# Query and key parts written straight into the rows of the attention stacks, without a stop in DRAM

**Profile.** The page is one execution under the profiler, slowest core; times in us unless marked ns, Lnnn a source line. Parts: engine busy times, 40 slices in busy tenths (PEclk is TensorE's granted clock), DMA queues, the critical chain, the costliest instruction groups (busy, mean ns, idle before and its releaser), DMA issues.

```text
span 1183.4 us, 16030 instructions
## 1 busy us (share of the span) xinstructions
PE 976.8 (83%) x5874; PEld 580.8 (49%) x5878; DVE 769.4 (65%) x1764; ACT 387.7 (33%) x766; POOL 295.7 (25%) x314
## 2 busy tenths in 40 slices
PE   6767999999978677635736689999999999896778
PEld 3332344465745455313414554554644447584667
DVE  6784688434289899899789772423432214898786
ACT  2213577612135334413424341361212302413121
POOL 2420000101034243243023343112332322360520
PEclk9865599999989797766868788999999999998889
DMA  8686400001864445400170266112101140450001
GB/s 277 95 135 131 63 2 3 1 1 51 127 178 81 80 82 118 78 3 2 41 122 2 67 163 115 37 38 82 37 0 54 36 86 2 155 106 3 0 1 36
DMA packets 88064, 79.58 MB, mean 67 GB/s; under 512 B 8968, under 2 KB 86448, under 8 KB 87729
## 3 DMA queue, kind: packets, MB, share of 16 engines
q1 hardware_dynamic: 87986, 78.56, 31.1%
HBM read 62.41 MB, written 15.60 MB: 66 GB/s over the span
## 4 chain that ended last, share of the span: by engine, by line
PE 59%; DVE 26%; DMA 5%; issue 4%; ACT 3%; POOL 2%; SPq 1%; DVEq 0%; POOLq 0%; ACTq 0%
PE bank L562 54%; DVE negm L1406 5%; PE bank L690 1%; DMA stkA<-scrq 1%; DMA stkA<-nm 1%; SPq L1988 1%; PE bank L576 1%; ACT E L1126 1%; DMA stkB<-nm 1%; DVE nm L1426 1%; DVE mxs L1569 1%; DVE stkB L1800 1%; DVE hr L1327 1%; DVE nmb L1424 1%; DVE tmp L1375 1%
## 5 line engine op out<-in xcount | busy, mean ns | idle before, releaser
L1406 DVE TENSOR_REDUCE negm<-bank 128x2 f32<-128x512 f32 (+1 forms) x256 | 162.9, 684 | 45.3 <-PE bank L562 43.9
L1126 ACT ACTIVATE E<-bank 128x512 f32<-128x512 f32 x256 | 140.8, 600 | 118.6 <-PE bank L562 116.9
L562 PE MATMUL bank<-hT,wB 128*128 128x512 f32 x272 | 126.0, 605 | 0.0
L1886 POOL TENSOR_TENSOR rstd<-ve,mhalf 128x2 f32<-128x2 f32 x48 | 35.1, 733 | 334.0 <-DVE ve L1319 333.9
L562 PE MATMUL bank<-stkA 96*128 96x128 bf16 (+5 forms) x768 | 94.8, 276 | 24.4 <-DMA stkA<-nm 13.9
L562 PE MATMUL bank<-E,vaug 128*32 128x128 f32 (+1 forms) x1536 | 98.8, 349 | 15.5 <-ACT E L1126 14.4
L562 PEld LDWEIGHTS bank<-stkA 96*128 96x128 bf16 (+5 forms) x768 | 62.2, 109 | 69.2 <-issue 32.4
L562 PE MATMUL bank<-stkB 96*128 96x128 bf16 (+5 forms) x768 | 83.8, 249 | 13.3 <-DMA stkB<-nm 5.2
L562 PEld LDWEIGHTS bank<-hT,wB 128*128 128x128 f32 x272 | 51.6, 194 | 60.1 <-issue 59.3
L562 PEld LDWEIGHTS bank<-stkB 96*128 96x128 bf16 (+5 forms) x768 | 58.2, 103 | 46.4 <-issue 21.7
L562 PE MATMUL bank<-wB 128*128 128x512 f32 x168 | 75.8, 594 | 0.0
(11 more groups left out here) (302 smaller groups left out, 1848.3 us busy)
## 6 DMA issues: line engine op xcount, KB each, us to landing
scrq<-parts SPq DMA_DIRECT2D x20, 384.0 KB, 2.6
scrk<-parts SPq DMA_DIRECT2D x16, 384.0 KB, 2.8
wB<-in_l_w SPq DMA_DIRECT2D x28, 128.0 KB, 2.3
wB<-in_l_b SPq DMA_DIRECT2D x28, 128.0 KB, 2.4
stkA<-scrq SPq DMA_DIRECT2D x4, 768.0 KB, 8.2
stkA<-scrk SPq DMA_DIRECT2D x6, 512.0 KB, 9.9
stkB<-scrq SPq DMA_DIRECT2D x4, 768.0 KB, 8.5
stkB<-scrk SPq DMA_DIRECT2D x6, 512.0 KB, 9.7
```

Of the source, the lines that this page charges most:

```text
L562: return e.matmul(out, lhsT, rhs, start=start, stop=stop, skip_group_check=True)
L1126: e.activation(eb[:, :], banks.buf(("cols", L, b, u))[:, :], ACT.Exp, scale=8 ** -0.5 if L == "L0x" else 0.25).then_inc(*inc("exp", L, b, u))
L1406: e.tensor_reduce(ng[:, o:o + hp], banks.buf(("rows", L, b, u))[:, :].rearrange("p (h s) -> p h s", h=hp), AX, ALU.max, negate=True).then_ ...
L1886: e.tensor_tensor(rstd[:, 2 * p:2 * p + 2], ve[:, 2 * p:2 * p + 2], mhalf[:, 2 * p:2 * p + 2], ALU.pow).then_inc(*inc("rstd", L, p))
```

**Timings so far.**

| | before |
|---|---|
| median of 3 runs (lowest to highest) | 1189.93 us (1183.33 to 1199.56) |
| profiled execution: own time / span | 1185.27 us / 1183.4 us |
| TensorE matmul busy | 976.8 us (83%) |
| VectorE / ScalarE / GpSimd busy | 769.4 / 387.7 / 295.7 us |
| mean granted TensorE clock | 0.889 |
| chain that ended last, by engine | PE 59%, DVE 26%, DMA 5%, issue 4% |
| read from DRAM / written to DRAM | 62.41 / 15.60 MB |

**Computes.**

```python
# layer 1's attention; the other softmax attentions have the same core
q = (x @ Wq.T).reshape(B, S, H, Dh).transpose(0, 2, 1, 3)
k = (x @ Wk.T).reshape(B, S, H, Dh).transpose(0, 2, 1, 3)
v = (x @ Wv.T).reshape(B, S, H, Dh).transpose(0, 2, 1, 3)
scores = jnp.einsum('bhqd,bhkd->bhqk', q, k) / math.sqrt(Dh)
...
attn = jax.nn.softmax(scores, axis=-1)
out = jnp.einsum('bhqk,bhkd->bhqd', attn, v)
```

**Change tried.** Every part now goes by transfers within SBUF from its buffer into the rows of the stack: two or three transfers for part 0, two or one for parts 1 and 2, six in all for each projected block of up to 128 features and 512 tokens. Those of part 0 are issued once part 0 is there, before parts 1 and 2. Only layer 1's cross-attention keys keep the way through DRAM. The separate units `stack0`, and `stack` other than for those keys, are gone, and the list of turns is written again without them. The score matmuls wait for the transfers of the parts. The core of the diff:

```diff
-Q_RUNS = ((0, 0, 3), (3, 0, 2), (5, 0, 1))
 K_RUNS = ((0, 0, 1), (1, 0, 1), (2, 0, 2), (4, 1, 2))
+SLOTS = {"q": ((0, 3, 5), (1, 4), (2,)), "k": ((0, 1, 2), (3, 4), (5,))}
...
-    stack = {k: [[("stack", L, k, hf)]] for k in "qk"}
+    stack = {k: [[("stack", L, k, hf)]] if (L, k) == ("L1x", "k") else [] for k in "qk"}
...
+        def rows_of(key, slot):
+
+            L, kind, hf = key[0], key[1], key[2] // 2 if key[0] == "L0x" else key[2]
+            first, n, heads = 16 * slot, 16, 4
+            if L == "L0x":
+                first, n, heads = 64 * (key[2] % 2) + 8 * slot, 8, H
+            elif (L, kind) != ("L3", "k"):
+                first, n, heads = 16 * slot + 8 * key[3], 8, H
+            to = (QS if kind == "q" else KS)[hf]
+            return to[first:first + n, 0:heads, :]
...
-                w.wait_ge(*at("stack", "L0x", "k", p))
-                w.wait_ge(*at("stack", "L0x", "q", p))
+                w.wait_ge(*at("part", "L0x", "k", p))
+                w.wait_ge(*at("part", "L0x", "q", p))
...
-            def sp1(*key):
-                n, bcol, dst = split_of(key)
-                w.wait_ge(*at("part2", *key))
-                put(dst, P.buf(key)[0:n, :, :], "part", *key, sem=f"d_part{P.index(key)}")
-                P.done(key, "part", *key)
...
-            def stack0(kind, p):
-                hf, r0 = p // 2, 64 * (p % 2)
-                src = scr[kind + "0"].rearrange("p (f t) -> p f t", t=2048)
-                w.wait_ge(*at("part", "L0x", kind, p))
-                if kind == "q":
-                    w.wait_ge(*at("down", "L0", 2 * hf + 1))
-                for s, q, n in Q_RUNS if kind == "q" else K_RUNS:
-                    put((QS if kind == "q" else KS)[hf][r0 + 8 * s:r0 + 8 * (s + n), :, :],
-                        src[q:q + n, :, p * 512:p * 512 + 512].rearrange("p (d h) t -> (p d) h t", h=H),
-                        "stack", "L0x", kind, p)
...
+            def put_part(key, part):
+                n = split_of(key)[0]
+                for slot in SLOTS[key[1]][part]:
+                    put(rows_of(key, slot), P.buf(key)[0:n, part, :], "part", *key, sem=f"d_part{P.index(key)}")
+
+            def sp0(*key):
+                if through_dram(key):
+                    return
+                room(key)
+                w.wait_ge(*at("part0", *key))
+                put_part(key, 0)
+
+            def sp1(*key):
+                w.wait_ge(*at("part1", *key))
...
+                    put_part(key, 1)
+                    w.wait_ge(*at("part2", *key))
+                    put_part(key, 2)
+                P.done(key, "part", *key)
```

More of the change, by code:

```diff
@@ L226, in half @@
     steps += [split(("L0x", "k", p)) for p in ps] + [[("xbias", "L0", b) for b in bs]]
-    steps += [[("stack0", "k", p)] for p in ps] + [[("l0v", b)] for b in bs] + [[("down", "L0", p)] for p in ps]
+    steps += [[("l0v", b)] for b in bs] + [[("down", "L0", p)] for p in ps]
     out["L0"] = steps
-    steps = layernorm("L0x", ps, lambda p: [[("l0q", p)], split(("L0x", "q", p)), [("stack0", "q", p), ("mrow", p)]])
+    steps = layernorm("L0x", ps, lambda p: [[("l0q", p)], split(("L0x", "q", p)), [("mrow", p)]])
     out["L0x"] = steps + attention("L0x", bs)
@@ L320 @@
 TURNS = """
[L321 to L355, removed]
@@ L356 @@
-b4 b1 B1 b4 b1 B1 b1 b4 b3 B3 b1 B1 w2 w5 B2 b4 b3 b4 b4 W1 b3 b3 b3 b1 b4 b1 B2 W2 b1 b4 B1 W1 b1 b4 b1 W1 B1 b4 B1
-W1 B1 b1 B4 b2 b4 B1 b4 W1 B1 b1 b1 b1 b1 B2 b2 A1 B2 b1 b4 b1 B1 b2 b2 b3 A1 B1 W1 B4 b1 B1 b1 B2 b1 b2 B1 b2 B2 b1
-b2 B6 b1 b2 B4 A2 B3 A1 B2 b1 A1 B3 A2 B6 A4 B1 b1 B2 A4
+W6 w6 w6 w6 W3 A3 a1 B1 W2 B1 W1 A3 a1 A3 a1 a2 a2 a2 a2 a2 a2 A1 a1 a1 a1 A2 W1 A1 W1 B1 b4 A2 B1 b4 A1 B2 A2 B2 b4
+B1 b3 b3 b3 b1 b2 b2 b2 b2 A1 B7 W1 A1 a3 a3 a3 a3 a3 a3 a3 a3 A1 a2 a2 a2 a2 a2 a2 a2 a2 a2 a2 A1 a3 a3 a3 a3 a1 a3
@@ new lines @@
+A1 a3 B1 A1 B1 b2 b1 B1 a4 B3 A1 a4 A1 a1 a4 a1 a4 A1 a1 a1 a3 A1 a1 a1 A1 a3 a1 a1 A2 a1 a3 a4 A2 a1 W2 A1 a4 A1 a3
+a4 a2 A1 a4 A1 a4 A1 a1 a1 A3 a1 a3 B1 a1 a2 a4 w1 W1 A1 a4 A1 a1 a4 a1 a4 A1 a1 A2 a1 a2 a1 a1 a4 A1 a2 a3 a3 W1 A1
+a4 a3 a3 a3 B1 a2 a2 a2 a3 a3 a4 a2 a2 a4 a3 a4 a3 A1 a1 a4 B1 a1 a1 a4 A2 a1 a3 a4 a3 a3 a2 a4 a3 a4 a3 a2 a3 a3 A1
+a1 a2 a1 a3 a3 a4 a4 A2 a3 a3 a3 a2 B2 a4 a4 a4 B1 a2 a4 B1 a4 a2 B3 A1 a1 a1 A2 a1 A2 a2 a2 B3 A1 B1 A1 a1 A2 a1 a1
+B2 A1 a2 a3 B2 A1 a3 a3 b2 b2 a2 a3 a3 b2 B1 b1 B1 a2 a3 a3 a2 b1 b2 b4 a2 A1 a1 A1 a2 B1 b4 B1 b1 b4 b1 b4 A1 B1 b1
@@ new lines @@
+b1 b3 b4 B1 b1 b1 B1 b3 b2 b3 A1 B2 b1 b2 b3 b2 b2 b1 b4 b4 b4 b4 b3 b1 b3 b4 b1 B4 b3 B2 b3 b1 B1 b4 B1 b2 b2 b2 b1
+b2 b3 B1 b1 b1 b3 b4 B1 b1 b1 b4 B1 b2 B2 b2 b4 b1 b2 b2 b2 B3 b2 b2 b3 b2 B2 b2 b3 b1 B1 b4 B3 b3 B1 b1 b4 b3 b3 B1
+b2 b1 b2 b3 b2 b2 b4 b1 b2 b2 b1 b4 b1 b3 b4 b1 b3 b4 b4 b4 B2 A1 b1 b4 b3 b1 B1 a1 b1 B1 b1 b1 W1 w1 B3 a1 B1 b1 b3
+b3 W1 b2 b3 b3 A1 B1 b1 b2 b2 b1 b3 b4 A1 B2 b3 b3 b2 b3 b3 A1 b2 b3 b3 w1 b2 B1 W1 b1 b1 b4 b3 b4 b4 B1 A3 B1 A1 B1
+A1 B1 A3 B1 W1 A1 B1 a2 a3 A1 a2 A3 B2 A1 B1 A7 a1 A1 a1 B1 A2 B2 a4 B2 A5 B1 A2 b2 b3 B1 b2 A1 W2 b1 A4 a2 B1 a2 a3
@@ new lines @@
+W1 B1 A1 a4 B1 a4 A1 a3 W1 B1 b1 B2 b2 b3 B3 b1 W1 A1 a4 a1 a2 a3 a3 A1 a4 A3 a4 a3 b2 A1 w1 A1 a1 B1 A1 a4 a4 a3 a4
+a3 a1 a1 a1 a4 A1 B1 b3 b3 b3 b3 A2 w2 a1 a4 a4 W3 a3 W1 A1 a1 a3 A3 a1 a3 A1 a4 A1 a2 w1 A2 a1 a1 a2 a1 A3 w2 a3 a4
+a3 a3 A1 a2 a2 a3 W3 b3 b3 b3 b3 A1 b3 A1 a2 a2 A1 B1 b4 b4 B1 b4 b1 B1 b4 w1 a1 B1 a4 b3 b3 A1 W1 a3 A1 a4 a4 A1 B1
+b1 b2 b4 b2 b3 A1 B6 b3 A1 b2 b1 B2 b3 b3 b3 b4 B1 b2 b3 B2 A1 B1 b2 B1 A2 b1 A1 a1 b3 W1 A2 B1 b1 b4 b4 B1 A2 B1 A2
+a2 a2 a2 a2 A2 B2 b1 B1 W1 w1 W1 B2 b1 b3 W1 B1 b1 b2 B5 b4 b4 B1 w1 B1 b2 b2 b2 b2 b3 W2 B1 A5 a2 a2 a3 B1 A1 a4 w1
@@ new lines @@
+A1 a3 b1 a3 b1 b3 B2 W1 B3 A1 a1 a2 a4 A3 a4 A1 a1 a1 A1 a4 a1 A1 a2 a1 a4 a4 B1 a4 a2 a4 a4 a2 b3 a3 B3 a3 a3 a4 a4
+B3 a3 a5 a4 a5 a5 a5 a5 B1 b1 a6 a6 A1 a2 B1 b3 b3 b3 b3 b3 a4 a4 A1 a1 b1 b2 a3 A3 a2 a4 a1 A1 a4 b2 b2 B1 a1 a2 A1
+a1 A3 a3 B1 A1 a3 a3 a4 A4 a1 a3 a1 a1 A1 a2 a3 a2 A1 B5 b2 b2 A2 a2 a2 B1 b2 b4 A1 B1 a1 a4 A1 a3 b3 B1 a1 b1 b3 A1
+b3 b4 b4 b1 B1 b4 b4 B1 A1 B2 b4 B1 A1 b2 B1 b3 b4 b4 b1 b3 A1 b2 b4 a4 B1 b3 b2 A1 b4 b4 A1 b2 B1 b4 a3 b4 A2 b1 b4
+b1 a1 b3 b4 A1 B1 b2 b4 b3 A1 b3 b3 b4 b3 A1 b4 B1 b3 A2 b2 A1 b4 a2 B1 b1 A1 a3 B1 a3 a1 A1 b1 b2 B2 A1 B2 A1 B1 a2
@@ new lines @@
+A1 a1 a2 a2 a2 a2 b3 A2 b4 b4 B1 b4 b3 B1 b3 B2 b3 b1 b1 B1 b2 b3 b2 B2 b4 b3 A5 a2 a2 a3 A2 a3 a3 a3 b1 b2 B1 b4 A1
+a1 a3 B1 A1 a1 a3 A1 a1 A3 b3 a1 a4 A1 a2 A2 a4 a4 a1 a1 A1 a3 A2 a4 A3 B2 A1 a4 a2 a1 a4 a2 A1 a4 B2 a1 a2 a2 a2 A1
+a1 a3 A1 a1 a3 a4 A1 a1 a1 a1 a1 B1 a1 b4 B1 A2 a3 A3 b4 B1 A1 a4 B1 b2 W1 A1 a1 W1 b1 A3 a1 b1 B1 A1 a2 A1 a4 A1 a1
+B1 A1 a1 A1 a1 B2 A2 B1 A2 a3 a3 A3 B1 A1 a1 B1 b3 b3 A1 B1 b2 A2 B1 b1 B2 A1 B1 b2 b2 b2 b2 A1 B2 A6 a1 a1 A1 a1 B5
+b2 b2 A1 B1 b2 a2 B1 b3 A1 a1 b3 b3 A1 B1 b4 b1 b2 b3 b3 B1 b4 b4 B2 b4 b4 B1 b2 B1 b4 b4 B1 b3 b4 b3 b1 b2 B1 b1 b3
@@ new lines @@
+b1 B1 a1 b1 B1 b1 a1 b2 b4 A1 b1 B1 b1 b2 b1 b1 B1 b2 b4 a1 B1 b2 b4 b3 b4 a1 A1 b3 B2 b1 b1 a1 B2 b4 a1 A1 B1 b4 A1
+b4 A1 B2 b1 B1 W1 A1 B1 b1 b1 b2 A1 a2 B1 a2 a2 B2 b1 b4 W1 B1 b2 B2 b1 b1 b2 B3 a2 a2 a2 a2 a2 B6 a2 B2 A1 B1 A1 B3
+A2 B3 A1 B1 A1 B2 b1 b1 A1 a1 a1 a4 B1 b1 b1 A2 B2 a2 a2 a2 A1 a1 b2 A2 B2 A1 B1 b1 A3 a3 a1 A1 a1 a2 a2 a2 a2 a2 a2
+a2 a2 a2 a2 A1 B2 A1 B2 b2 b2 B1 A5 a2 a2 a3 b1 b1 b1 b1 A1 a4 A1 B1 a3 A1 a1 a3 a3 a4 a4 B2 a1 B1 A1 a4 A4 a2 a2 A1
+a1 a4 a4 A1 a3 a4 a4 A1 a2 a2 a4 a2 A2 B1 a1 a4 B1 a4 a3 W1 B1 A1 a1 a2 a4 B1 A2 a1 a3 W1 a1 a4 a3 a1 B2 a3 B2 b3 b4
@@ new lines @@
+b4 a1 a2 a3 a1 a1 a1 a1 B2 b1 b1 a1 b1 A2 a1 A1 W2 B3 a1 a4 a1 a3 a3 A1 B1 W9 a3 B1 b3 W2 A1 B2 b1 b2 b2 b2 B1 W3 A3
+a1 A1 b2 a1 b1 B1 a2 A3 W1 a1 A2 a1 A1 a1 a2 A1 a2 A5 W1 A1 a1 A2 B5 A1 B3 A2 B2 b2 b2 b3 B1 b4 B1 b3 b3 A1 w3 W1 w6
+B1 b4 b1 B1 b4 b1 B1 b1 b4 b3 B3 b1 B1 w2 w5 B2 b4 b3 b4 b4 W1 b3 b3 b3 b1 b4 b1 B2 W2 b1 b4 B1 W1 b1 b4 b1 W1 B1 b4
+B1 W1 B1 b1 B4 b2 b4 B1 b4 W1 B1 b1 b1 b1 b1 B2 b2 A1 B2 b1 b4 b1 B1 b2 b2 b3 A1 B1 W1 B4 b1 B1 b1 B2 b1 b2 B1 b2 B2
+b1 b2 B6 b1 b2 B4 A2 B3 A1 B2 b1 A1 B3 A2 B6 A4 B1 b1 B2 A4
@@ L433, in build @@
         scr = {n: nc.dram_tensor("scr" + n, (3, 256 * 1024), BF, kind="Internal").ap()
-               for n in ("q0", "k0", "q", "k")}
+               for n in ("k",)}
         scrm = nc.dram_tensor("scrm", (1, 2048), BF, kind="Internal").ap()
-        scr["k4"] = nc.dram_tensor("scrk4", (3, 64 * 1024), BF, kind="Internal").ap()
         def a2(ap, a):
@@ L496, in split_of, with through_dram, stacked @@
             if L == "L0x":
[L497 to L500, removed]
+                return 128, bias[:, 6:7] if kind == "q" else bias[:, 7:8]
             if (L, kind) == ("L3", "k"):
-                return 64, None, scr["k4"].rearrange("p (f t) -> f p t", t=1024)[:, :, hf * 512:hf * 512 + 512]
-            dst = scr[kind].rearrange("p (f t) -> f p t", t=1024)[c * 128:c * 128 + 128, :, hf * 512:hf * 512 + 512]
-            return 128, bias[:, 8 + c:9 + c] if (L, kind) == ("L1x", "k") else None, dst
+                return 64, None
```

(87 more changed lines are left out.)

**Outcome.** Change in run time: +5.7%.

The changed kernel takes 1260.25 us in the median (1250.76 to 1261.42, 10 runs) against 1188.4 us before: the ratio is 1.0567, 95% interval 1.0522 to 1.0611. It is 5.7% slower, though it reads 36.46 MB from DRAM instead of 62.41 and writes 2.63 MB instead of 15.60. All ratios in this document are of fast runs: some executions of a kernel ran slower, at a lower granted clock, and are left out of them.

What follows compares the result with a forecast made beforehand. The prediction took TensorE to bound the kernel for most of its length. From 1190 us it subtracted 11 us ahead of the first scores and 7 us elsewhere, and added 2 us, giving 1174 us, range 1148 to 1198 us.

Steps and rivals of the forecast that it cites:

- That TensorE bounds the kernel and the other half's work hides most of the detour: Whole kernel: TensorE matmuls busy 83% of the span, 59% of the chain; interleaved turns hide most of the DRAM detour.
- That the direct way saves a landing and frees 11 us ahead of the first scores: Half A's first cross-attention scores: direct transfers need no landing in between, freeing 9 to 15 us, counted as 11 us.
- That pieces of 128 KB land in 2.8 to 10.1 us, so that a stack is complete 8 to 14 us after its first issue: Half A's first cross-attention stack: 128 KB pieces land in 2.8 to 10.1 us; complete 8 to 14 us after 47.95 us.
- 2 us as the price of the direct transfers: Added cost: more issues, and ScalarE perhaps waiting for part buffers held until six transfers have landed, 2 us.
- its two landing times: The 2.8 and 10.1 us in which pieces of 128 KB landed, taken from the trace of the kernel before.
- That part buffers held for six landings cost 2 us, and at worst some 24 us: Three part buffers: 2 us with more issues; at worst free some 7 us later at each of ten heads, a third uncovered.
- The forecast's worst case of 1214 us: Every 128 KB piece lands in 10.1 us, kernel takes about 1214 us; chance of slower by over 2%: 0.11.
- That SyncE, no longer stopped by landings, helps elsewhere by 7 us: Elsewhere: SyncE no longer stops for landings ahead of the maxima's transfers; 7 us saved on that and on other heads.
- The sum of the terms, 16 us saved: Whole kernel: 11 us and 7 us saved, 2 us added, taking 1190 us to 1174 us.

**Why the prediction was wrong.**

The forecast was 1174 us, in a range of 1148 to 1198; the kernel took 1260.25 us against 1188.4 us before.

**Main cause.** Nearly every direct transfer writes 128 KB into 8 adjacent rows (SBUF partitions) of a stack, and 8 adjacent rows took in only 58 GB/s, so the 24 transfers of one half in layer 1 needed 54 us where the reads from DRAM, into bands of 16 to 48 rows, ran at 125 to 167 GB/s. With transfers of the same number and size into every sixth row instead, the kernel went from 1.0567 to 0.9888 of the time before, all of the loss and a gain of 1.1% besides. It was not the source: the kernel before, made to read from DRAM in pieces of 8 adjacent rows, also moved 58 GB/s. Nor was it the DMA engines' busy share: with every second row in layers 1 and 2 the share stayed at 0.52 to 0.56, the rate was 134 to 145 GB/s, and the kernel took 1205.49 us.

**That TensorE bounds the kernel and the other half's work hides most of the detour.** Right for the kernel before: its chain had 59% of TensorE and 5% of DMA. It didn't carry over. With two stacks that take 54 us to fill the transfers are no longer hidden, and DMA went to 15% of the chain.

**That the direct way saves a landing and frees 11 us ahead of the first scores.** The change as made didn't show it: the first score matmul came 7.1 us later than before, at 78.8 us. With the transfers into every sixth row it came at 65.2 us, 6.5 us earlier than before, so the direction was right and the size too high. That this shortens the kernel isn't shown: the chain of that run goes through VectorE and GpSimd there (58 to 72 us), and layer 1's first mask matmul came at 326.8 us, 3.8 us later than before. In the changed kernel SyncE's six issues for half B, of 0.6 us at first and some 2 us later, also stood ahead of the small transfers of mask rows and ones that the first score needs; the last of those landed 14.66 us after its issue.

**That pieces of 128 KB land in 2.8 to 10.1 us, so that a stack is complete 8 to 14 us after its first issue.** This is the step that failed. It read the landing time of one piece as if the next pieces landed beside it. At 58 GB/s every piece takes 2.3 us of its own, one after the other: layer 1's two stacks for half A were complete 58.2 us after their first issue. The sum has 2 us as the price of the direct transfers; the profiled execution became 77.9 us longer, 54.5 us of it between the first scores and the end of layer 1's attention, and the whole loss went once the rows were spread.

The forecast priced the number and size of the transfers and the trip saved; it didn't ask into how many rows, and which, each one writes. Nor are its two landing times from like pieces: the trace of before gives them for layer 3's keys alone, and those pieces land in 32 rows. Layer 0's keys had pieces of 128 KB into 8 adjacent rows, four in each half, but the trace gives no landing time for these. And the DMA share above 1 in layer 1's reads was no sign of speed: from 82 to 84 us, among the reads of layer 0's keys for half B, the kernel before had a share of 1.11 at 67 GB/s.

**That part buffers held for six landings cost 2 us, and at worst some 24 us.** The direction was right, but the size follows from the slow landing. ScalarE waited 45.4 us in three waits for a buffer in the changed kernel (30.2 for half A's transfers, 15.2 for half B's), 9.8 us with every second row in layers 1 and 2, 6.6 us with every sixth row throughout. The forecast's worst case of 1214 us let a landing grow by 7 us at each head, a third of it uncovered; layer 1's 24 pieces for one half needed some 54 us together.

**That SyncE, no longer stopped by landings, helps elsewhere by 7 us.** With slow landings it turned round: 24 issues took 37.12 us, and transfers of maxima behind them were late. TensorE waited 46.9 us for the maxima (27.3 and 19.6) instead of 27.1 us. With every sixth row, 24 issues took 15.96 us and TensorE waited 15.7 us, less than before, as the forecast had it; what that is worth in time was not measured alone.

The sum of the terms, 16 us saved, is close to what the idea is worth once the rows are spread: 1.1% of 1188.4 us is 13 us. That is another kernel than the one forecast, and no term of the sum is confirmed by it. Where in the kernel these 13 us lie isn't settled: the profiled executions of that variant and of before differ by 3.0 us in span (1186.4 and 1183.4 us) the other way.

**What to carry to other kernels.**

Beside the number of transfers and their bytes, the rows that each one lands in set how long they take: here 58 GB/s or 138 to 171 GB/s for the same number and size. Before traffic is cut into more, narrower transfers, look at which partitions each one writes; if the order of rows is free, as in the contraction of a matmul, spread them with a step rather than giving each transfer a block of adjacent rows. And price a burst by its bytes over the rate that it will reach, not by the landing time of one piece.

**What the runs showed of the hardware.**

- At the same DMA share, 0.52 to 0.58, transfers of 128 KB moved 58 GB/s into 8 adjacent rows, 134 to 145 GB/s into every second row of 16, and 138 to 171 GB/s into every sixth of 48. Into 16 adjacent rows it was 115 to 122 GB/s at a share of 1.15. A busy share alone doesn't tell how much the DMA engines move.
- SyncE's issuing slowed with the transfers ahead of it: 24 issues took 37.12 us at 58 GB/s, and 15.96 to 16.82 us at 134 to 171 GB/s.
- The Trainium skill's page "SBUF — State Buffer", section "Door 1: The DMA port swizzle", states that DMA bandwidth goes by how many of 16 ports the partitions reach, about 27 GB/s each, four neighbouring partitions sharing one; an estimate from that page is 54 GB/s for 8 adjacent rows and 109 GB/s for every second of 16 or for 16 adjacent. The traces agree for 8 adjacent rows (58 GB/s, from SBUF and from DRAM alike) and in that both others are faster. But both came out above the estimate and not alike: 16 adjacent rows at 115 to 122 GB/s, every second row of 16 at 134 to 145 GB/s.
- The Trainium skill's page "DMA: Bandwidth & Descriptors", section "Why a DMA increments its semaphore by 16 and not by 1", states that a transfer runs on the largest number of engines up to 16 that divides the slowest dimension of both sides. That would be 8 for 8 rows and 16 for 16, and the shares of 0.58 and 1.15, one twice the other, agree in their ratio. In this case that was not what cost the time: with every second row the share stayed at 0.52 to 0.56, and the rate went from 58 to 134 to 145 GB/s.
